# Perceiver cross-attention kernel: the head's loads and layer-norm statistics in another order

## The diff under test

The first lead tile and the nine norm columns lie side by side in one input of the host and come in one load of 548 bytes a partition; the second lead tile is a load of its own behind it. Before, both lead tiles came in one load and the columns in a second one. The first tile's statistics, root, reciprocal and hat are apart from the second's. GpSimd makes the second hat. The high part of the first lead transpose moves from ScalarE to VectorE. On VectorE the statistics of group 0 move behind both halves of `wk_lo` and both low parts of the lead pair, and on ScalarE group 0's root moves behind the second `wk_hi` and the second lead transpose's high part. TensorE's opening products on zeros go from 9 to 7.

```diff
@@ -49,7 +49,7 @@
 EPS = 1e-5
 TINY = 1e-12
 KN = 4
-WARM = 9
+WARM = 7


 CW = 9
@@ -69,7 +69,7 @@
 WHOLE_UNTIL = TILES - 4


-def build_kernel(nc, x, ctx_rows, wq, wk, wv, wo, w1, w2, wqT, wkT, wvT, woT, fc1, fc2, cols, consts, rows,
+def build_kernel(nc, x, ctx_rows, lead_cols, wq, wk, wv, wo, w1, w2, wqT, wkT, wvT, woT, fc1, fc2, consts, rows,
                  chunk_select, bias_rows, out):
     ctx = ExitStack()
     with ctx:
@@ -81,7 +81,8 @@


         cst = sb("cst", [P, CCW])
-        col = sb("col", [P, CW])
+        lead = sb("lead", [P, D + CW])
+        lead_x, col = lead[:, 0:D], lead[:, D:D + CW]
         ones_sq = sb("ones_sq", [P, P])
         ident_s = sb("ident", [P, P])
         row = sb("row", [P, RW])
@@ -238,6 +239,9 @@
         fold_d_ready = sem("fold_d_ready")
         fold_ready = sem("fold_ready")
         x_hat_ready = sem("x_hat_ready")
+        lead_var_ready = sem("lead_var_ready")
+        lead_std_ready = sem("lead_std_ready")
+        lead_r_ready = sem("lead_r_ready")
         wkf_ready = sem("wkf_ready")
         wk_hi_ready = sem("wk_hi_ready")
         wk_lo_ready = sem("wk_lo_ready")
@@ -358,8 +362,8 @@

         @block.sync
         def _(sp):
-            sp.dma_start(ctx_s[:, LEAD, 0:2, :], ctx_v[:, 0:2, :]).then_inc(ctx_in[LEAD], 16)
-            sp.dma_start(col[:, :], cols).then_inc(in_small, 16)
+            sp.dma_start(lead[:, :], lead_cols).then_inc(in_small, 16)
+            sp.dma_start(ctx_s[:, LEAD, 1, :], ctx_v[:, 1, :]).then_inc(ctx_in[LEAD], 16)
             sp.dma_start(ctx_s[:, 0, 1:GROUP, :], ctx_v[:, 2:1 + GROUP, :]).then_inc(ctx_in[0], 16)
             sp.wait_ge(ctx_in[LEAD], 16)
             sp.dma_start(ctx_s[:, 1, :, :], ctx_v[:, 1 + GROUP:1 + 2 * GROUP, :]).then_inc(ctx_in[1], 16)
@@ -438,6 +442,9 @@
                                     ALU.mult).then_inc(fold_d_ready, 1)
             pool.wait_ge(eye_ready, 1)
             nc.gpsimd.tensor_scalar(ident_r[:, :], ident, 1.0, 0.0, ALU.mult, ALU.add).then_inc(ident_ready, 1)
+            pool.wait_ge(r_ready, 1)
+            nc.gpsimd.tensor_scalar(x_hat[:, 1, :], ctx_s[:, LEAD, 1, :], mv[:, LEAD, 1, 0:1], ln_r[:, LEAD, 1:2],
+                                    ALU.subtract, ALU.mult).then_inc(x_hat_ready, 1)
             for j in range(2):
                 pool.wait_ge(x_hat_ready, j + 1)
                 nc.gpsimd.tensor_scalar(z[:, LEAD, j, :], x_hat[:, j, :], 1.0, 1.0, ALU.mult, ALU.add).then_inc(z_ready, 1)
@@ -655,23 +662,25 @@
                 nc.scalar.activation(wk_hi[:, half * HALF:(half + 1) * HALF], k_ps[1][:, half, :],
                                      ACT.Copy).then_inc(wk_hi_ready, 1)

-            def lead_high(j, bank):
-
-                act.wait_ge(zT_ready, j + 1)
+            def lead_high():
+
+                act.wait_ge(zT_ready, 2)
                 act.wait_ge(one_zero_ready, 1)
-                nc.scalar.activation(zT_hi[:, 2, j * P:(j + 1) * P], ps[:, bank, j * P:(j + 1) * P], ACT.Identity,
+                nc.scalar.activation(zT_hi[:, 2, P:2 * P], ps[:, 7, P:2 * P], ACT.Identity,
                                      bias=one_zero[:, 0:1], scale=1.0).then_inc(hi_ready, 1)

             act.wait_ge(in_small, 16)
             act.wait_ge(eye_ready, 1)
             act.wait_ge(fold_d_ready, 1)
             nc.scalar.activation(fold[:, :], ident, ACT.Identity, bias=fold_d[:, :], scale=col[:, 0:1]).then_inc(fold_ready, 1)
-            group_std(LEAD, -1, end=2)
+            act.wait_ge(lead_var_ready, 1)
+            nc.scalar.activation(ln_std[:, LEAD, 0:1], mv[:, LEAD, 0:1, 1], ACT.Sqrt, bias=eps_c(0),
+                                 scale=1.0).then_inc(lead_std_ready, 1)
+            group_std(LEAD, -1, first=1, end=2)
             weight_high(0)
-            lead_high(0, 6)
+            weight_high(1)
+            lead_high()
             group_std(0, 0, first=1)
-            weight_high(1)
-            lead_high(1, 7)
             square_half(0, 0, 0)
             square_half(0, 0, 1)
             norm(0, 0, 0)
@@ -773,12 +782,18 @@
                 dve.wait_ge(std_ready, group + 2)
                 nc.vector.reciprocal(ln_r[:, slot, first:end], ln_std[:, slot, first:end]).then_inc(r_ready, 1)

-            def lead_hats():
-
-                dve.wait_ge(r_ready, 1)
-                for j in range(2):
-                    nc.vector.tensor_scalar(x_hat[:, j, :], ctx_s[:, LEAD, j, :], mv[:, LEAD, j, 0:1], ln_r[:, LEAD, j:j + 1],
-                                            ALU.subtract, ALU.mult).then_inc(x_hat_ready, 1)
+            def first_hat():
+
+                dve.wait_ge(lead_std_ready, 1)
+                nc.vector.reciprocal(ln_r[:, LEAD, 0:1], ln_std[:, LEAD, 0:1]).then_inc(lead_r_ready, 1)
+                dve.wait_ge(lead_r_ready, 1)
+                nc.vector.tensor_scalar(x_hat[:, 0, :], lead_x, mv[:, LEAD, 0, 0:1], ln_r[:, LEAD, 0:1],
+                                        ALU.subtract, ALU.mult).then_inc(x_hat_ready, 1)
+
+            def first_lead_high():
+
+                dve.wait_ge(zT_ready, 1)
+                nc.vector.tensor_scalar(zT_hi[:, 2, 0:P], ps[:, 6, 0:P], 1.0, None, ALU.add).then_inc(hi_ready, 1)

             def lead_low(j, bank):

@@ -822,16 +837,17 @@
             nc.vector.memset(eps_tile[:, 1:2], EPS * EPS).then_inc(eps_ready, 1)
             nc.vector.memset(zeros[:, :], 0.0).then_inc(eps_ready, 1)

+            dve.wait_ge(in_small, 16)
+            nc.vector.bn_stats(bn[:, LEAD, 0, :], lead_x).then_inc(bn_ready, 1)
+            dve.wait_ge(bn_ready, 1)
+            nc.vector.bn_aggr(mv[:, LEAD, 0, :], bn[:, LEAD, 0, :]).then_inc(lead_var_ready, 1)
             dve.wait_ge(ctx_in[LEAD], 16)
-            stats(LEAD, range(2))
+            stats(LEAD, range(1, 2))
             dve.wait_ge(bn_ready, 2)
-            aggregate(LEAD, range(2))
-            rstd(LEAD, -1, end=2)
-            lead_hats()
-            dve.wait_ge(ctx_in[0], 16)
-            stats(0, range(1, GROUP))
-            dve.wait_ge(bn_ready, 1 + GROUP)
-            aggregate(0, range(1, GROUP))
+            aggregate(LEAD, range(1, 2))
+            first_hat()
+            rstd(LEAD, -1, first=1, end=2)
+            first_lead_high()

             def weight_low(half):
                 dve.wait_ge(wk_hi_ready, half + 1)
@@ -839,11 +855,15 @@
                                         wk_hi[:, half * HALF:(half + 1) * HALF].bitcast(F32),
                                         ALU.subtract).then_inc(wk_lo_ready, 1)

+            lead_low(0, 6)
             weight_low(0)
-            lead_low(0, 6)
-            rstd(0, 0, first=1)
             weight_low(1)
             lead_low(1, 7)
+            dve.wait_ge(ctx_in[0], 16)
+            stats(0, range(1, GROUP))
+            dve.wait_ge(bn_ready, 1 + GROUP)
+            aggregate(0, range(1, GROUP))
+            rstd(0, 0, first=1)
             dve.wait_ge(ctx_in[1], 16)
             stats(1, range(0, 2))
             head_sums(0, 0, 0, 0)
@@ -1338,10 +1358,11 @@
     chunk_select = np.repeat(np.eye(2 * MC, dtype=np.float32), TOK, axis=1)

     arrays = {
-        "x": lay(x[0]), "ctx": lay(ctx_1024[0]), "wq": lay(L0_xattn_wq), "wk": lay(L0_xattn_wk), "wv": lay(L0_xattn_wv),
+        "x": lay(x[0]), "ctx": lay(ctx_1024[0]),
+        "lead_cols": lay(np.concatenate([np.asarray(ctx_1024[0]).reshape(P, TILES, D)[:, 0, :], cols], axis=1)), "wq": lay(L0_xattn_wq), "wk": lay(L0_xattn_wk), "wv": lay(L0_xattn_wv),
         "wo": lay(L0_xattn_wo), "w1": lay(L0_xattn_w1), "w2": lay(L0_xattn_w2), "wqT": lay(np.asarray(L0_attn_Wq).T),
         "wkT": lay(np.asarray(L0_attn_Wk).T), "wvT": lay(np.asarray(L0_attn_Wv).T), "woT": lay(np.asarray(L0_attn_Wo).T.reshape(2, 2, ROWG, AD, D).transpose(2, 1, 0, 3, 4).reshape(P, D)),
-        "fc1": lay(L0_ffn_fc1_q), "fc2": lay(L0_ffn_fc2_q), "cols": lay(cols), "consts": consts, "rows": lay(rows),
+        "fc1": lay(L0_ffn_fc1_q), "fc2": lay(L0_ffn_fc2_q), "consts": consts, "rows": lay(rows),
         "chunk_select": chunk_select,
         "bias_rows": lay(np.concatenate([np.asarray(v).reshape(MC, P) for v in (L0_xattn_b1, L0_ffn_fc1_bias)])),
     }
```

## The computation

```python
Kn = layernorm(K, ln1_g, ln1_b)              # K is the context, 6272 x 128
k = split_heads(Kn @ wk); v = split_heads(Kn @ wv)      # 16 heads of 64
kn = k / max(norm(k), 1e-12)                 # and the same for q
attn = einsum('bhqd,bhkd->bhqk', qn, kn)     # no softmax
out = einsum('bhqk,bhkd->bhqd', attn, v)
x = Q + out @ wo + bo                        # 64 queries; then an MLP, a small attention, an FFN
```

## Where the time went without the edit

| | |
|---|---|
| time, median of 3 | 184.28 us (184.18 to 184.87) |
| profiled execution | 184.44 us, span 182.7 us |
| busy share of the span | PE 97%, DVE 88%, POOL 85%, ACT 84% |
| VectorE busy in 8 to 10, 14 to 16, 18 to 20 us | 2.00 us of 2.00 in each |
| TensorE busy in 20 to 25 and 100 to 165 us | 5.00 of 5.00, 64.92 of 65.00 us |
| fold matrix (ACT L668) | starts at 5.22 us, takes 0.49 us; TensorE's first product with it at 5.77 us |
| granted TensorE clock | 1.00 throughout |

### One profiled run, no edit

One profiled execution on the slowest core, in us unless ns is written; L12 is line 12 of the kernel. 1 busy time (PEld: TensorE's weight loads), 2 busy tenths in 40 slices (PEclk: granted clock), 3 DMA queues, 4 the chain that ended last, 5 costly groups with the idle time before them and its releaser, 6 DMA issues.

```text
span 182.7 us, 3353 instructions
## 1 busy us (share of the span) xinstructions
PE 176.6 (97%) x1019; PEld 132.0 (72%) x1019; DVE 161.7 (88%) x451; ACT 152.7 (84%) x396; POOL 154.7 (85%) x163
## 2 busy tenths in 40 slices
PE   7999999999999999999999999999999999999993
PEld 2355666677887788888888888788878788668762
DVE  2799999999989989999999999999999999954441
ACT  3566799998999999999999999999899888536431
POOL 3327888989979989999999999999988989898930
PEclk9999999999999999999999999999999999999999
DMA  5999302002002001020020200000000000000000
GB/s 172 281 315 371 118 2 61 0 0 59 0 4 57 2 15 44 0 61 0 0 57 0 59 2 4 0 0 0 0 4 2 0 2 0 2 4 0 4 4 7
DMA packets 6050, 7.81 MB, mean 43 GB/s; under 512 B 768, under 2 KB 3720, under 8 KB 6032
## 3 DMA queue, kind: packets, MB, share of 16 engines
q1 hardware_dynamic: 5664, 7.04, 12.7%
q10 hardware_dynamic: 368, 0.56, 0.9%
HBM read 7.57 MB, written 0.03 MB: 42 GB/s over the span
## 4 chain that ended last, share of the span: by engine, by line
PE 68%; DVE 13%; ACT 8%; POOL 5%; DMA 2%; issue 2%; SPq 0%; ACTq 0%; POOLq 0%
PE ps L1056 9%; PE ps L1095 9%; PE ps L1058 9%; PE ps L1057 9%; PE ps L1087 9%; PE ps L1086 9%; PE ps L1018 3%; DVE kn L816 3%; DVE n L800 3%; PE ps L1181 3%; ACT kn_hi L595 3%; POOL kn_lo L472 3%; ACT k_sq L610 2%; DMA col<-in_cols 2%; PE ps L1082 2%
## 5 line engine op out<-in xcount | busy, mean ns | idle before, releaser
L472 POOL TENSOR_TENSOR kn_lo<-kn,kn_hi 128x1024 fp32r<-128x1024 f32 (+1 forms) x45 | 103.5, 2311 | 6.0 <-ACT kn_hi L595 5.9
L816 DVE SCALAR_TENSOR_TENSOR kn<-rinv,ps 128x512 f32<-128x512 f32 x98 | 66.4, 678 | 1.7
L800 DVE TENSOR_REDUCE n<-k_sq 128x8 f32<-128x512 f32 x98 | 62.7, 679 | 1.7 <-ACT k_sq L610 1.2
L610 ACT ACTIVATE k_sq<-ps 128x512 f32<-128x512 f32 x98 | 53.7, 596 | 2.1 <-PE ps L1058 0.8
L595 ACT ACTIVATE kn_hi<-kn 128x512 fp32r<-128x512 f32 x86 | 54.1, 637 | 1.3
L1056 PE MATMUL ps<-wk_lo,zT_hi 128*128 128x512 f32 x96 | 40.3, 420 | 0.0
L1058 PE MATMUL ps<-wk_hi,zT_hi 128*128 128x512 f32 x96 | 37.9, 395 | 0.0
L1057 PE MATMUL ps<-wk_hi,zT_lo 128*128 128x512 f32 x96 | 37.9, 394 | 0.0
L1086 PE MATMUL ps<-kn_hi,z_lo 128*128 128x512 f32 x86 | 35.7, 415 | 0.1
L1087 PE MATMUL ps<-kn_hi,z_hi 128*128 128x512 f32 x86 | 33.9, 395 | 0.0
L1095 PE MATMUL ps<-kn_lo,z_hi 128*128 128x512 f32 x86 | 27.2, 395 | 0.0
(11 more groups left out here) (190 smaller groups left out, 185.5 us busy)
## 6 DMA issues: line engine op xcount, KB each, us to landing
ctx_s<-in_ctx SPq DMA_DIRECT2D x11, 256.0 KB, 2.7
row<-in_rows SPq DMA_DIRECT2D x1, 832.0 KB, 6.1
wk_s<-in_wk ACTq DMA_DIRECT2D x2, 256.0 KB, 3.5
wv_s<-in_wv SPq DMA_DIRECT2D x1, 512.0 KB, 3.9
wq_s<-in_wq SPq DMA_DIRECT2D x1, 512.0 KB, 4.0
out_w<-in_wo SPq DMA_DIRECT2D x1, 512.0 KB
fc_q<-in_fc SPq DMA_DIRECT2D x2, 256.0 KB, 4.3
out_w<-in_w SPq DMA_DIRECT2D x1, 256.0 KB
```

Source lines behind the costliest of these rows:

```text
L472: nc.gpsimd.tensor_tensor(kn_lo[:, buf, at:INNER], kn[:, buf, at:INNER], kn_hi[:, buf, at:INNER].bitcast(F32), ALU.subtract).then_inc(kn_l ...
L610: nc.scalar.activation(k_sq[:, buf, half * HALF:(half + 1) * HALF], k_ps[buf][:, half, :], ACT.Square).then_inc(sq_ready, 1)
L800: nc.vector.tensor_reduce(n2[:, buf, half * HH:(half + 1) * HH], heads(k_sq[:, sq, :])[:, half * HH:(half + 1) * HH, :], AX_X, ALU.add).th ...
L816: nc.vector.scalar_tensor_tensor(heads(kn[:, buf, :])[:, h, :], rinv[:, buf, h].unsqueeze(2).broadcast_to([P, HH, XD]), 1.0 / TINY, k_ps[k ...
```

## Forecast, written ahead of the run

The prediction took VectorE to bound the head until TensorE is full at about 20 us. An earlier fold against exposed statistics left VectorE 0.5 to 0.8 us later, partly won back: 0.5 us more, 184.8 us, range 183.9 to 185.6.

## On the chip

Slower: a run takes 0.87% more time than it did.

The changed kernel took 186.0 us (185.52 to 186.84) against 184.72 us for the kernel before, a ratio of 1.0087 with a 95% interval of 1.0072 to 1.0101: slower by 1.3 us. The profiled span is 184.3 us against 182.7 us. The kernel before took 184.4 to 185.3 us in 16 of its 19 later executions and 186.4 to 186.5 us in the other three; that the opening is the cause there too is likely but not shown, since none of the three was profiled.

The account below looks back on a forecast made before the run.

Parts of the forecast that it names:

- VectorE sets the pace in the head: Head: from 6.66 us VectorE's instructions follow almost without idle time until about 20 us; only then is TensorE full.
- Columns and first lead tile in one load bring the fold forward by 0.8 to 0.95 us: Opening: joint load there at about 3.85 us; fold, both wk_hi halves and second wk_lo 0.8 to 0.95 us earlier.
- The statistics, once hidden in VectorE's wait for wk_hi, are now exposed, with the root's round trip behind them: VectorE behind wk_lo: group 0's statistics, aggregation, root and reciprocal exposed; reciprocal at about 9.85 us.
- z of group 0 comes 1.3 us later: GpSimd, reader of group 0's reciprocal: started at 8.69 us before, so z comes about 1.3 us later.
- The transposed group's low part starts at about 12.9 us, 0.8 us later than before: VectorE after z: low part moves from 12.13 us, with about 0.4 us slack, to about 12.9 us; tile 2's keys too.
- 0.5 to 0.8 us later on VectorE, of which some is won back before TensorE is full at 20 us; 0.5 us in all: Sum over the head: VectorE 0.5 to 0.8 us later, some won back before 20 us, forecast 0.5 us more.

## Review

### Why the prediction had the direction right and the size wrong

The main cause of the longer time is the new place of the layer-norm statistics of group 0 (tiles 2 to 4) in VectorE's program, behind both `wk_lo`, with their root on ScalarE moved likewise. With that alone undone, the changed kernel took 184.03 us, a ratio of 0.9954 to the kernel before, instead of 1.0087. Done alone to the kernel before, the ratio was 1.0128; part of that is a later rise of TensorE's clock in the opening, and between the fastest executions (186.41 and 184.40 us) it is 2.0 us.

Measured from the start of the second `wk_hi` on ScalarE to the start of the queries' statistics `x_bn` on VectorE, the kernel before took 8.73 us and the late order 10.73 to 10.74 us in three profiles in which TensorE's clock didn't fall. So the late order costs 2.00 us: 1.48 us for the statistics, the aggregation, the root's round trip and the reciprocal, now exposed, and 0.49 us of later transposed tiles. The fall of TensorE's clock costs 0.30 us more (11.03 us in the changed kernel). In the profile of the changed kernel the second `wk_hi` came 0.74 us earlier (7.92 to 7.18 us). 2.00 + 0.30 - 0.74 = 1.56 us is what VectorE was behind (16.65 to 18.21 us), and the span grew by 1.6 us.

- *VectorE sets the pace in the head.* Right. VectorE's scalings of the keys were 1.54 to 1.59 us late from 16.8 us to the last tile, and in six kernels whose `x_bn` started between 16.58 and 20.69 us, 166.0 to 166.1 us were left from there to the end. ScalarE's squares were as late as VectorE (1.55 us) from 18 us on, so behind the head these rows don't tell the two apart.
- *Columns and first lead tile in one load bring the fold forward by 0.8 to 0.95 us.* The load landed at 3.52 us, 0.33 us before the forecast, and the fold's first product began at 4.60 us instead of 5.77, 1.17 us earlier. But TensorE's clock had not risen yet: the two passes of that product took 1.58 us instead of 1.13, and only 0.74 us arrived at the second `wk_hi`. The forecast 7.65 us for the second `wk_lo` was 7.81.
- *The statistics, once hidden in VectorE's wait for wk_hi, are now exposed, with the root's round trip behind them.* Right as a mechanism. Statistics and aggregation, 0.67 and 0.31 us, had run in a wait, and now followed `wk_lo`; VectorE then idled 0.36 us for the root. The reciprocal, forecast to be done at 9.85 us (the terms given for it add up to 9.90), started at 10.00 us and ended at 10.17.
- *z of group 0 comes 1.3 us later.* It came 1.64 us later (9.27 to 10.91 us), 0.34 us more than forecast: 0.16 us from the later `wk_lo`, the rest from hand-overs between engines that the forecast left out.
- *The transposed group's low part starts at about 12.9 us, 0.8 us later than before.* This is the term that failed: it started at 13.68 us, 1.55 us later. Of the missing 0.78 us, 0.34 us are z's; 0.30 us are TensorE's clock, of which the forecast knew nothing: z's lateness left TensorE idle for 2.27 us, the clock was then granted at 0.50, and the transposes took 0.84 us instead of 0.55. From z to the low part it was 2.77 us, and 2.47 us where products on zeros in the idle time kept the clock at 1.00. The last 0.14 us are the forecast's own path from z to the low part, 2.33 us, taken too short.
- *0.5 to 0.8 us later on VectorE, of which some is won back before TensorE is full at 20 us; 0.5 us in all.* This step failed too: VectorE was 1.56 us behind at `x_bn`, and nothing was won back by 20 us or later. What was made up was TensorE's lag: its transposes of group 1 were 2.77 us late at 21.67 us, the next ones 1.76 us at 34.19 us, and from 58 us on it was 1.6 us late as VectorE was.

By the Trainium skill, page "TensorE: Matmul & The Clock Gate", section "What's actually happening", the array runs at 1.2 GHz by default, and activity releases it to 2.4 GHz. The traces show both levels: three keys' products of 512 columns started 0.43 us apart in the stretch granted 0.50 (13.12, 13.54, 13.97 us) and 0.23 us apart at 1.00 (9.14, 9.37, 9.60 us). By the Trainium skill, same page, section "Wait — 56ns, not 53.3ns?", such starts lie 426.7 and 215.7 ns apart; the first agrees, the second is a little under the 0.23 us here.

What stays open: the 0.30 us of the clock rests on one profile with the fall, against three without it that agree within 0.01 us. The times, 185.83 us with the clock kept against 186.0 us without, in comparisons of their own, are too near to show it. How large the gain of the other parts is wasn't measured part by part, nor with an opening at full clock; whether 7 opening products on zeros instead of 9 have a share in when the clock rises wasn't tried.

### What to carry to other kernels

Before you move work behind something else on the engine that sets the pace, look whether it now runs in one of that engine's waits: there it is free, and anywhere later it can cost its full time, and what hangs on its result is late by the round trips as well (here 0.98 us of work cost 2.00 us). To price a change in a head, follow the pace-setting engine to one fixed instruction behind the head, and compare that instruction's start: here its lateness went to the end one to one. A long idle time of another engine, and a fallen clock on the chain of waits, can be mostly a symptom; filling the idle time tells.

### What the runs showed of the hardware

- The granted clock of the view reads 1.00 from the start, but the opening products of 512 columns start 0.43 us apart (five of them take 2.1 us), and products on the same zeros at 10.68 us in the kernel that keeps TensorE busy took 1.25 us for five. So in the opening the durations, not that column, tell the clock.
- The clock rose at different moments in different executions. The first clock record of the traces, full clock, lies at 5.55 us in the kernel before and the changed one, at 7.32 us in the changed kernel with TensorE kept busy, at 6.77 us with the order undone, and at 10.53 and 10.68 us in the kernel before with the order changed, without and with more products. The two passes of the first fold product took 1.13 us at 5.77 us in the kernel before, and 2.07 us at 5.92 us in the same kernel with the order changed, whose second fold product still took 1.91 us.
- Idle time of the same length did not always lower the clock: after 2.27 us of it the changed kernel was granted 0.50, after 2.28 us in the kernel before with the order changed it was 1.00. Over whole executions the mean granted clock was 0.988 to 0.991 in all ten of the changed kernel, 0.997 to 1.00 in the ten with products in its idle time, and 0.991 in one of four of the kernel before with the order changed.
